# Mamba's sum over states: half on TensorE, the other half's products on GpSimd, step sizes on VectorE, one pass of statistics

### What does this kernel compute?

```python
xn = layernorm(x); x = x + mamba(xn)       # mamba normalizes xn again, and returns xn + y @ W_out.T
xs, z = split(norm(xn) * gamma + beta) @ W_in.T
u = silu(causal_conv(xs, 4 taps) + conv_b) # 256 channels
dt_low, Bc, Cc = split(u @ W_xproj.T)      # 16, 16, 16
delta = softplus(dt_low @ W_dt.T + b_dt)
h = exp(delta * A) * h + (delta * u) * Bc  # 256 channels x 16 states, over 1024 tokens
y = sum over states of h * Cc, + u * D_param
y = y * silu(z)
```

### What does the change do?

The first half (c = 0) is still multiplied by C on VectorE, but its sum over states is now made by TensorE: two matmuls with the identity add each state to PSUM banks 4 and 5, which start from u * D. The second half is multiplied and added on GpSimd. For the batches after the first, all preparation goes through banks 6 and 7. The step sizes (delta, and delta * u) move from GpSimd to VectorE. The two norms take their statistics once: the second variance is computed from the first, two roots follow each other on GpSimd, and the outer normalized x plus its residual becomes one scaling; for the third and fourth batch ScalarE applies both scalings.

```diff
+def dve_twice_norm_piece(nc, k, dve, ch, sm, b, piece, out):
+
+    if piece in (0, 1):
+        for t in range(4 * piece, 4 * piece + 4):
+            last = nc.vector.bn_stats(k.bn6[:, t, :], k.X_all[:, 8 * b + t, :])
+        ch.link(last)
+    elif piece == 2:
+        for t in range(8):
+            last = nc.vector.bn_aggr(k.mv[:, t, :], k.bn6[:, t, :])
+        ch.link(last)
+        nc.vector.tensor_scalar(k.var_eps[:], k.mv[:, :, 1], EPS, None, ALU.add)
+        nc.vector.tensor_scalar(k.twice_var[:], k.mv[:, :, 1], 1.0 + EPS, EPS * EPS, ALU.mult, ALU.add)\
+            .then_inc(sm["vars"], 1)
+    elif piece == 3:
+        dve.wait_ge(sm["roots"], 2 * b + 2)
+        if b >= 3:
+            dve.wait_ge(sm["kept"], b - 2)
+        nc.vector.tensor_scalar(k.kept_gain[:], k.rstd[:], 1.0, None, ALU.add)
+        nc.vector.scalar_tensor_tensor(k.kept_shift[:], k.mv[:, :, 0], -1.0, k.rstd[:], ALU.mult, ALU.mult)
+        ch.link(nc.vector.scalar_tensor_tensor(k.twice_shift[:], k.mv[:, :, 0], -1.0, k.twice_rstd[:], ALU.mult, ALU.mult))
+        dve.sem_inc(sm["norm_cols"], 1)
+    elif piece in (4, 5):
+        if piece == 4 and b >= 1:
+            dve.wait_ge(sm["xnT_ps"], 2 * b)
+        for t in range(4 * (piece - 4), 4 * (piece - 4) + 4):
+            last = nc.vector.tensor_scalar(out[:, t, :], k.X_all[:, 8 * b + t, :], k.twice_rstd[:, t:t + 1],
+                                           k.twice_shift[:, t:t + 1], ALU.mult, ALU.add)
+        last.then_inc(sm["xn2"], 1)
+    elif piece in (6, 7):
+        for t in range(4 * (piece - 6), 4 * (piece - 6) + 4):
+            X = k.X_all[:, 8 * b + t, :]
+            last = nc.vector.tensor_scalar(X, X, k.kept_gain[:, t:t + 1], k.kept_shift[:, t:t + 1], ALU.mult, ALU.add)
+        ch.link(last)
+
+
+def pool_twice_root(nc, k, pool, sm, b, ln):
+
+    pool.wait_ge(sm["vars"], b + 1)
+    root, var = ((k.rstd, k.var_eps), (k.twice_rstd, k.twice_var))[ln]
+    nc.gpsimd.tensor_tensor(root[:], var[:], k.minus_half[:], ALU.pow).then_inc(sm["roots"], 1)
...
+def conv_bank(q, c, g):
+    return 6 + g if q else 4 + 2 * c + g
+
+
+def gate_bank(q, w):
+    return 6 if q else (6, 4)[w]
 
 
 def rates_bank(q):
-
-    return 4 if q else 0
+    return 6 if q else 0
+
+
+def delta_bank(q, c):
+    return 6 if q else 4 + 2 * c
+
+
+def input_bank(q, pair):
+    return 6 + pair % 2 if q else 4 + pair
...
+    def accumulate(N):
+        b, n = N // NSTATE, N % NSTATE
+        if n == 0:
+            take_banks(4, 5)
+            pe.wait_ge(sm["ud"], 2 * b + 1)
+            for g in range(2):
+                nc.tensor.matmul(k.ps[:, 4 + g, :], k.ident[:], half(k.y_sum[b % 2][:, 0, :], g), start=True, stop=False)
+            bank_reader[4] = bank_reader[5] = ("gated", 2 * b + 1)
+        pe.wait_ge(sm["prod"], N + 1)
+        for g in range(2):
+            mm = nc.tensor.matmul(k.ps[:, 4 + g, :], k.ident[:], half(k.h[:, 2 * (n % 2), :], g), start=False,
+                                  stop=(n == NSTATE - 1))
+        mm.then_inc(sm["summed"], 1)
...
         if N + 1 < len(steps):
             drive(N + 1, 0)
             drive(N + 1, 1)
+        accumulate(N)
         if n == 2 and b >= 1:
             results(b - 1)
...
+    def normalize(q):
+        act.wait_ge(sm["norm_cols"], q + 1)
+        act.wait_ge(sm["xnT_ps"], 2 * q)
+        for t in range(8):
+            ins = nc.scalar.activation(k.XN2s[:, t, :], k.X_all[:, 8 * q + t, :], ACT.Identity, scale=k.twice_rstd[:, t:t + 1],
+                                       bias=k.twice_shift[:, t:t + 1])
+            if t % 4 == 3:
+                ins.then_inc(sm["xn2"], 1)
+
+    def keep_normalized(q):
+        for t in range(8):
+            X = k.X_all[:, 8 * q + t, :]
+            ins = nc.scalar.activation(X, X, ACT.Identity, scale=k.kept_gain[:, t:t + 1], bias=k.kept_shift[:, t:t + 1])
+        ins.then_inc(sm["kept"], 1)
...
-            if n in (2, 3, 5, 6):
-                at = (2, 3, 5, 6).index(n)
-                take_convolved(q, at // 2, at % 2)
+            if n in (2, 5):
+                take_convolved(q, n // 3, 0)
+                take_convolved(q, n // 3, 1)
+            if n == 6:
+                take_gate(q, 0)
+                activate(q)
             if n == 7:
-                activate(q)
-                take_gate(q, 0)
                 take_gate(q, 1)
             if n == 8:
                 take_low(q)
@@ -1988,6 +2076,10 @@
                 soften(q)
             if n == 11:
                 direct(q, 1)
+        if n == 12 and b + 2 < k.B:
+            normalize(b + 2)
+        if n == 13 and b + 2 < k.B:
+            keep_normalized(b + 2)
...
+S_NORM_STEPS = {1: 0, 2: 1, 4: 2, 8: 3}
...
-    def gate(b):
-        dve.wait_ge(sm["y_sum"], 32 * (b + 1))
+    def gate(b, c):
         dve.wait_ge(sm["z"], 2 * b + 2)
-        for c in range(2):
-            z = k.z[b % 2][:, c, :]
-            nc.vector.tensor_tensor(z, z, k.y_sum[b % 2][:, c, :], ALU.mult).then_inc(sm["gated"], 1)
+        z = k.z[b % 2][:, c, :]
+        if c == 0:
+            dve.wait_ge(sm["summed"], NSTATE * (b + 1))
+            nc.vector.tensor_tensor(z, z, both(k.ps[:, 4:6, :]), ALU.mult).then_inc(sm["gated"], 1)
+        else:
+            dve.wait_ge(sm["y_sum"], 2 * NSTATE * (b + 1))
+            nc.vector.tensor_tensor(z, z, k.y_sum[b % 2][:, 1, :], ALU.mult).then_inc(sm["gated"], 1)
...
+    def step_size(q, c):
+        dve.wait_ge(sm["soft"], 2 * q + 2)
+        dve.wait_ge(sm["relu"], 2 * q + c + 1)
+        delta = k.delta[q % 2][:, c, :]
+        nc.vector.tensor_tensor(delta, delta, k.soft[:, c, :], ALU.add).then_inc(sm["delta"], 1)
+        dve.wait_ge(sm["delta"], 2 * q + c + 1)
+        dve.wait_ge(sm["u"], q + 1)
+        nc.vector.tensor_tensor(k.soft[:, c, :], delta, k.u[:, c, :], ALU.mult).then_inc(sm["du"], 1)
+
     def norm_piece(b, piece):
-        dve_norm_piece(nc, k, dve, ch, sm, b, piece, k.XN2s)
-
-    for piece in range(13):
+        dve_twice_norm_piece(nc, k, dve, ch, sm, b, piece, k.XN2s)
+
+    for piece in range(8):
         norm_piece(1, piece)
     for n in (6, 7):
         dve_combine(nc, k, dve, ch, moe, n)
     take_rates(0)
+    step_size(0, 0)
+    step_size(0, 1)
     for N, (b, n) in enumerate(state_steps(k)):
         for c in range(2):
             dve.wait_ge(sm["da"], N * 2 + c + 1)
             dve.wait_ge(sm["drive"], N * 2 + c + 1)
-            if N >= 2:
-                dve.wait_ge(sm["y_sum"], N * 2 - 3 + c)
+            if N >= 2 and c == 0:
+                dve.wait_ge(sm["summed"], N - 1)
+            if N >= 2 and c == 1:
+                dve.wait_ge(sm["y_sum"], 2 * N - 2)
             nc.vector.tensor_tensor_scan(k.h[:, 2 * (n % 2) + c, :], k.da[:, 2 * (n % 2) + c, :], both(k.ps[:, 2 * c:2 * c + 2, :]),
                                          0.0, ALU.mult, ALU.add).then_inc(sm["scan"], 1)
-        if n == 0 and b >= 1:
-            gate(b - 1)
+        if n in (0, 1) and b >= 1:
+            gate(b - 1, n)
         if n == 3 and b >= 1:
             add_results(b - 1)
+        if n == 11 and b + 1 < k.B:
+            step_size(b + 1, 0)
+            step_size(b + 1, 1)
         if n == 12 and b + 1 < k.B:
             take_rates(b + 1)
-        if 1 <= n <= 13 and b + 2 < k.B:
-            norm_piece(b + 2, n - 1)
+        if n in S_NORM_STEPS and b + 2 < k.B:
+            norm_piece(b + 2, S_NORM_STEPS[n])
         dve.wait_ge(sm["c_row%d" % (N % 2)], 16 * (N // 2 + 1))
-        for c in range(2):
-            dve.wait_ge(sm["scan"], N * 2 + c + 1)
-            h = k.h[:, 2 * (n % 2) + c, :]
-            nc.vector.tensor_tensor(h, h, k.c_rows[N % 2], ALU.mult).then_inc(sm["prod"], 1)
-    gate(k.B - 1)
+        dve.wait_ge(sm["scan"], N * 2 + 1)
+        h = k.h[:, 2 * (n % 2), :]
+        nc.vector.tensor_tensor(h, h, k.c_rows[N % 2], ALU.mult).then_inc(sm["prod"], 1)
+    gate(k.B - 1, 0)
+    gate(k.B - 1, 1)
     add_results(k.B - 1)
...
-            sp.wait_ge(sm["prod"], 2 * (N - 1))
+            sp.wait_ge(sm["prod"], N - 1)
+            sp.wait_ge(sm["y_sum"], 2 * N - 3)
         sp.dma_start(k.c_rows[N % 2], k.c_dram[b][n, :].partition_broadcast(P)).then_inc(sm["c_row%d" % (N % 2)], 16)
...
-    def step_size(q, c):
-        pool.wait_ge(sm["soft"], 2 * q + 2)
-        pool.wait_ge(sm["relu"], 2 * q + c + 1)
-        delta = k.delta[q % 2][:, c, :]
-        nc.gpsimd.tensor_tensor(delta, delta, k.soft[:, c, :], ALU.add).then_inc(sm["delta"], 1)
-        pool.wait_ge(sm["delta"], 2 * q + c + 1)
-        pool.wait_ge(sm["u"], q + 1)
-        nc.gpsimd.tensor_tensor(k.soft[:, c, :], delta, k.u[:, c, :], ALU.mult).then_inc(sm["du"], 1)
-
     for ln in range(2):
-        pool_norm_root(nc, k, pool, sm, 1, ln)
-    step_size(0, 0)
-    step_size(0, 1)
+        pool_twice_root(nc, k, pool, sm, 1, ln)
     for N, (b, n) in enumerate(state_steps(k)):
-        for c in range(2):
-            pool.wait_ge(sm["prod"], 2 * N + c + 1)
-            if n == 0:
```

(72 more changed lines are left out.)

### What did one profiled run look like?

How to read it: one execution, slowest core, us unless ns; L and a number is a source line. 1 busy time by engine, 2 the same in 40 slices (tenths; PEclk the granted TensorE clock), 3 DMA queues, 4 the chain that set the end, 5 groups by cost and what they waited for, 6 DMA issues and landing times.

```text
span 2914.6 us, 54384 instructions
## 1 busy us (share of the span) xinstructions
PE 2592.7 (89%) x20224; PEld 1692.7 (58%) x20224; DVE 2034.5 (70%) x4632; ACT 1700.9 (58%) x3282; POOL 901.8 (31%) x931
## 2 busy tenths in 40 slices
PE   7999999999999999879998768878766979999979
PEld 4666766676667667854447646667665623333325
DVE  4666566656665664468884459999997868888844
ACT  4777567756775676331223367787862436677762
POOL 1000002001200110371324758677865112322220
PEclk9999999999999999999999879899898979999999
DMA  6000000000000000220002211112222530110001
GB/s 192 2 1 2 1 3 10 2 2 6 6 2 1 6 6 22 71 68 8 10 10 72 71 43 68 65 60 75 72 73 89 191 102 2 60 60 3 2 2 30
DMA packets 79941, 114.22 MB, mean 39 GB/s; under 512 B 10109, under 2 KB 48172, under 8 KB 79680
## 3 DMA queue, kind: packets, MB, share of 16 engines
q1 hardware_dynamic: 71488, 97.07, 10.1%
q0 software_dynamic: 8192, 13.67, 1.7%
HBM read 77.66 MB, written 35.78 MB: 39 GB/s over the span
## 4 chain that ended last, share of the span: by engine, by line
PE 26%; issue 13%; POOL 12%; DVE 6%; ACT 3%; DMA 1%; SPq 0%; POOLq 0%; ACTq 0%; DVEq 0%
POOL arena L2097 7%; PE ps L2326 5%; PE ps L1205 3%; PE ps L1399 3%; PE ps L2297 2%; PE ps L2284 2%; POOL arena L996 2%; ACT arena L2406 2%; PE ps L2288 2%; PE ps L1408 1%; POOL slots_in L981 1%; PE ps L688 1%; PE ps L699 1%; PE ps L1196 1%; DVE Wqkv L2447 1%
## 5 line engine op out<-in xcount | busy, mean ns | idle before, releaser
L400 ACT ACTIVATE arena<-arena 128x640 f32<-128x640 f32 (+7 forms) x512 | 393.3, 769 | 169.0 <-DVE arena L502 164.3
L502 DVE CUSTOM_DVE_ANT_0 arena<-ps,causal 128x512 f32<-128x512 f32 (+3 forms) x512 | 282.4, 589 | 262.4 <-PE ps L278 260.8
L387 ACT ACTIVATE arena<-ps 128x512 f32<-128x512 f32 (+1 forms) x640 | 334.6, 548 | 192.1 <-PE ps L291 190.9
L2447 DVE TENSOR_REDUCE Wqkv<-ps 128x2 f32<-128x1024 f32 (+2 forms) x320 | 345.3, 1114 | 87.9 <-PE ps L2288 60.5
L2097 POOL TENSOR_TENSOR arena<-arena,W 128x1024 f32<-128x1024 f32 x128 | 332.5, 2617 | 141.3 <-DVE W L2049 141.3
L1805 PE MATMUL ps<-rope,arena 128*128 128x128 f32 x2048 | 282.5, 300 | 103.5 <-ACT rope L1944 57.0
L2406 ACT ACTIVATE arena<-ps 128x1024 f32<-128x1024 f32 (+1 forms) x320 | 291.9, 939 | 134.0 <-PE ps L2297 131.0
L291 PE MATMUL ps<-ident,arena 128*128 128x128 f32 x2304 | 343.8, 281 | 18.8 <-ACT arena L400 17.6
L1805 PEld LDWEIGHTS ps<-rope,arena 128*128 128x128 f32 x2048 | 268.1, 213 | 133.7 <-issue 79.2
L580 POOL COPY arena<-arena 128x512 f32<-128x512 f32 x64 | 39.3, 614 | 990.5 <-DVE arena L526 607.5
L312 PE MATMUL ps<-arena,rope 128*64 128x128 f32 x4608 | 336.4, 281 | 0.0
(11 more groups left out here) (265 smaller groups left out, 4248.4 us busy)
## 6 DMA issues: line engine op xcount, KB each, us to landing
select<-c_rows SPq DMA_DIRECT2D x64, 512.0 KB, 3.5
arena<-q_dram SPq DMA_DIRECT2D x4, 2048.0 KB, 8.8
arena<-k_dram SPq DMA_DIRECT2D x4, 2048.0 KB, 14.1
q_dram<-arena SPq DMA_DIRECT2D x24, 256.0 KB, 3.7
k_dram<-arena SPq DMA_DIRECT2D x24, 256.0 KB, 3.8
arena<-slots_in SPq DMA_DIRECT2D x8, 640.0 KB, 5.6
slots_out<-arena SPq DMA_DIRECT2D x8, 640.0 KB, 4.2
slots_in<-select SPq DMA_DIRECT2D x4, 640.0 KB, 6.4
```

The lines of the kernel that those rows point to most:

```text
L387: nc.scalar.activation(k.probT[:, n % 2, b0 * P:(b0 + nb) * P], k.ps[:, 4 + m % 2, 0:nb * P], ACT.Copy)\
L400: nc.scalar.activation(k.prob[:, i % 2, h, 0:w], k.prob[:, i % 2, h, 0:w], ACT.Exp, bias=k.neg_max[:, i % 2, h:h + 1], scale=-1.0, accum_o ...
L502: ins = nc.vector.tensor_tensor_reduce(k.prob[:, i % 2, h, 512 * g:512 * g + w], k.ps[:, banks[h], 0:w], k.causal[:, first:first + w], 1.0 ...
L2447: nc.vector.tensor_reduce(k.least[:, g, As[0]:As[-1] + 1, i % 4, c, :], k.ps[:, 2 * slot:2 * slot + 2, 0:len(As) * w].rearrange("p h (a w) ...
```

### How fast was the old version?

| What | us |
|---|---|
| median of three runs | 2914.34 |
| time of the profiled execution | 2916.71 |
| its span in the trace | 2914.6 |
| first scan starts | 1731.7 |
| last scan starts | 2213.8 |
| whole kernel, TensorE busy | 2592.7 |
| whole kernel, VectorE busy | 2034.5 |
| whole kernel, ScalarE busy | 1700.9 |
| whole kernel, GpSimd busy | 901.8 |
| all 128 scans of the Mamba stage (VectorE) | 285.5 |
| its 128 products with C (VectorE) | 155.1 |
| its 128 additions to y_sum (GpSimd) | 332.5 |
| its 2048 drive matmul records (TensorE) | 282.5 |

### What did the forecast say?

The prediction took the bound to move from VectorE to TensorE in the three batches with preparation. 29 us lost against 26 won, plus a few microseconds for clock dips, gave 2924 us, range 2895 to 2946.

### Faster or slower?

New time over old: 1.0059, so slower.

The changed kernel took 2933.86 us, the median of eight runs (2931.91 to 2934.24), against 2916.06 us for the kernel before in as many runs (2913.04 to 2921.09). The ratio is 1.0059, with a 95% interval of 1.0048 to 1.007. The profiled execution spans 2934.4 us, 19.8 more than before.

The account below looks back on a forecast made before the run.

Parts of the forecast that it names:

- That the bound moves to TensorE, with 8.7 us for a convolution step: Three batches with preparation: TensorE needs about 124 to 128 us a batch, and 8.7 in a convolution step against 7.15 before.
- 130 to 132 us for each batch with preparation, and 30 us lost in them: First three batches: each takes 130 to 132 us against 120 to 122 before, 30 us lost in all.
- Step sizes on VectorE, 4.7 us: Batches with preparation: two pairs, 4.7 us, stand in VectorE's order behind ScalarE's exponent and logarithm.
- Two shared banks make TensorE wait: Batches with preparation: all preparation shares two banks, so TensorE also waits for ScalarE's evictions; no separate size given.
- The last batch wins 20 us, from 7.3 to 5.9 us a step: Last batch, without preparation: 16 steps go from 7.3 to about 5.9 us, 20 us won from 117.00.
- The opening wins 4, the tail 2: Stage's opening wins about 4 us, as VectorE needs half of GpSimd's 9.4 us for step sizes; its tail wins 2.
- Clock dips on the bounding engine, a few microseconds: Whole stage: clock dips now fall on the bounding engine and add a few microseconds.
- 29 lost against 26 won: Whole stage: 29 us lost in batches with preparation against 26 won in last batch, opening and tail, before clock dips.
- the TensorE term: Batches with preparation: TensorE's added sums, 16 times 1.7 us plus opening matmuls of 1.7, make it the bound.

### Why was the prediction right, and where its terms were not?

**The main cause.** The change moves the bound from VectorE to TensorE in the three batches that prepare the next one, and then puts the step sizes where both engines wait for them. In the third batch TensorE is busy for 125.65 of 136.80 us, where it was busy for 100.19 of 120.30 before. With TensorE's sum left out the kernel took 2910.17 us against 2933.86, with only the step sizes put back on GpSimd it took 2913.49, and with both edits 2894.01. The kernel before took 2914 to 2917 us in the same sessions. So each of the two costs about 20 us: without both the kernel would be some 20 us faster than before (a bound only, as most of the first half's sum is missing there), with one of them it is level, and with both it loses 18. With the state loop of before, and the step sizes on GpSimd, the rest of the change is a gain of 7 us (2909.28).

**That the bound moves to TensorE, with 8.7 us for a convolution step: right for the steps with convolutions.** The sum costs 1.72 us a step (two 512-wide float32 matmuls), and the trace shows 8.72 us from one convolution step to the next, without a hole, against 7.15 for the drives and the convolution before. In two batches TensorE is busy for 125.6 us. The prediction had 124 to 128, though its own terms (96 to 102, and 17 times 1.7) add up to 125 to 131. The product that VectorE no longer makes would have been worth 1.1 us a step, but in these steps VectorE was no longer the limit: it now waits 66.3 us in all for decays, where it waited 15.3. Around states 10 and 11 the bound is not TensorE: it stands there for 4.10 and then 5.31 us in the third batch. And in the last four states of a batch the change wins, 24.7 us over the three batches, which the prediction did not set apart.

**130 to 132 us for each batch with preparation, and 30 us lost in them: the loss right, by two errors that cancel.** The batches took 133.4, 136.8 and 136.8 us, some 4 us more than forecast. But a batch before was also longer than the 120 to 122 us that the prediction took: those came from windows of about 120 us that did not begin at a batch. From first scan to first scan the kernel before needs 127.3, 129.0 and 120.3 us. The loss is 6.0 + 7.8 + 16.5 = 30.3. It is smaller in the first two, where VectorE was also relieved of norms. In the third, with the loop of before and the step sizes on GpSimd, the other parts of the change still cost 3.7 us (124.0 against 120.3), and which of them was not tried.

**Step sizes on VectorE, 4.7 us: the mechanism right, the size off by almost two.** The four operations take 9.0 us in the changed kernel, because GpSimd multiplies and adds the second half at the same time, and two of them need 3.28 and 3.37 instead of 1.20. With the state loop of before, where GpSimd is idle at that moment, the same four take 4.8. And all of it stands in VectorE's order after a wait of 8.26 us for ScalarE, so it can't hide: the steps of states 10 and 11 take 28.3 us against 21.1 with the step sizes on GpSimd, which starts on them during that wait and goes on beside the scans.

**Two shared banks make TensorE wait: small.** With the sum left out, preparation on four banks took 2907.2 us and on two banks 2910.17; the ratios to the kernel before, 0.9969 and 0.9995, lie 7.6 us apart, so the banks cost 3 to 8 us at most. In the changed kernel TensorE is busy for 65.84 of the 67 us of the third batch in which the convolutions stand.

**The last batch wins 20 us, from 7.3 to 5.9 us a step: the step that failed.** It wins 10.4. Its plain steps went from 6.6 to 5.5 us, which is just one product. The 7.3 was 117.00 us divided by 16, but that window began 11 us ahead of the batch (2097 us, where its first scan starts at 2108.32), as the plain step of 6.6 us, which the prediction had also read, should have shown. Four steps at the start of the batch, with the gates and the output, take 8.1, 8.8, 5.7 and 10.0 us, 2.2 more in all than before (9.2, 6.6, 6.8, 7.8).

**The opening wins 4, the tail 2: the opening's size right by luck, the tail too large.** From GpSimd's first root of the norm to the first scan the kernel before took 36.0 us and the changed one 32.3, so 3.7 are won. But not by the quicker step sizes, as the prediction had it: on VectorE the four operations take 4.9 us, from 1716.11 to 1721.0, yet they come behind 8.98 us of combining the experts' results, while GpSimd made them beside it. With the step sizes put back on GpSimd the same stretch took 32.2 us. The gain thus comes from the rest of the change, which here is the one pass of statistics. The tail, from the last state's scan to the first statistics of the next sub-layer, goes from 19.6 to 19.0 us.

**Clock dips on the bounding engine, a few microseconds: not shown.** Taken over the second and third batch the granted clock rose, from 0.92 and 0.93 to 0.96, and it is 1.00, the level of 2.4 GHz, over the 67 us in which TensorE streams. It is 0.85 in the 34 us around states 10 to 13, where TensorE had stood for 4.10 and 5.31 us. There a state's drives take 5.93 us where they otherwise take 3.73, but TensorE then stands 5.31 us for VectorE, so this costs nothing that the trace shows. The sum behind that wait takes 3.66 where it otherwise takes 1.88, and these 1.8 us may delay the steps that follow. No run sets this apart.

**The sum.** 29 lost against 26 won gave +3, and about 7 for the clock made the forecast 2924 us, or +10 over the time before. Measured were +17.8. In the traces the stage loses 30.3 us in three batches and wins 10.4 in the last, 3.7 in the opening and 0.6 in the tail, which is +15.6. The other 4.2 of the 19.8 us between the two traced executions lie ahead of the opening (2.9) and behind the tail (1.3). The executions traced with the same code ahead of the opening differ there by up to 5.3 us. The direction came from the TensorE term. The forecast was short by the last batch (10 us too much won), and the 7 us for the clock, which no run shows, made up for most of that: that it came so near is in part luck.

### What carries over to other kernels?

Before work is moved to an engine with idle time, add up its streaming work for each kind of step: here TensorE had a sixth to a fifth of its time free on average, but next to none in the steps with a convolution (7.15 us of streaming), and 1.72 us went on top of every one of them. An operation that waits for another engine's long result may do better on an engine that has nothing else on the critical chain, even if it is slower there: in this kernel GpSimd at 2.00 us an operation beat VectorE at 1.20 by 20 us, and with the state loop of before by 6. And measure a period from one event to its next occurrence, not from a window of round length.

### What did the runs show of the hardware?

**VectorE and GpSimd shut each other out of SBUF.** At the step sizes of the third batch of the changed kernel VectorE makes four operations with two SBUF inputs, of 1.20, 3.28, 3.37 and 1.23 us, which take 1.20 to 1.23 each when GpSimd is idle. GpSimd makes its product and its sum beside them:

```profile
2104.38 3.27 POOL L2200 TENSOR_TENSOR W<-W,select 128x1024 f32<-128x1024 f32 x1 [8.13 <-DVE W L2149]
2107.72 3.21 POOL L2204 TENSOR_TENSOR arena<-arena,W 128x1024 f32<-128x1024 f32 x1
```

VectorE's first operation starts at 2104.22, ahead of GpSimd, and keeps its 1.20 us; GpSimd's product needs 3.27, where the same product takes 2.35 at its shortest. VectorE's second (3.28, from 2105.45) ends at 2108.73, 1.08 after GpSimd's at 2107.65, and its third (3.37, from 2108.65) ends at 2112.02, 1.09 after GpSimd's sum at 2110.93. So each ran only once the other had let go. The scans, whose second input is in PSUM, kept their 2.27 us throughout. Scalings with one SBUF input are held up too: in the opening eight of them take 8.17 us with GpSimd's step sizes beside them and 2.14 us without. The Trainium skill, in "SBUF — State Buffer", section "SBUF: two separate sides", calls the shared pair of ports "an exclusive lock, not a bandwidth split", which an instruction holds to its end and which VectorE needs for operations with two SBUF inputs or in a 2-port perf mode. The trace agrees for the operations with two SBUF inputs, with the 1.08 and 1.09 us above.

**A wait put down to ScalarE was in part TensorE's.** In the changed kernel VectorE's scans wait 66.3 us for decays, 18 times, though ScalarE was busy for only 100.10 of 136.80 us in the third batch. Three of these waits, of 8.26 us each, are mostly ScalarE's own work on the softplus. Ahead of others ScalarE itself waits in its order for the convolution's result:

```profile
DVE W L2149 <- ACT arena L2020: 66.3, 18, 8.3
ACT W L1941 <- PE ps L1781: 63.7, 12, 8.0
```

The columns are who waited for whom, us in total, times, and the longest in us, from the first scan on. The change lets ScalarE evict both results of a pair at one state, so that the second eviction stands ahead of the next decay by one state more than before. With the sum left out this looks like the next limit: states 0 to 9 still took 77.0 us in the third batch, against 70.7 before. That this order is the cause of that remainder was not tried.
